# A layer norm applied on GpSimd in another form, and routing weights normalised in the expert stage

## The edit

There are two parts. On GpSimd the norm is applied as `x * rstd + shift` with `shift = -mean * rstd`, in place of `(x - mean) * rstd`; so `neg` and `shift` are now worked out for all columns of a group, also in the last three groups, which had none. On VectorE the router no longer sums, inverts and scales the picked scores: it stores the picked scores as they are. The expert stage sums the 32 stored scores of each gathered row and inverts the sum (`weight_sum`, once for each expert), the factor `wscale` goes into the square of the hidden values, and the inverse into the last product.

```diff
             def norm(c, cols):
-                first = slice(max(cols.start, J), cols.stop)
-                with_first = cols.stop > J
                 pool.tensor_scalar(ve[:, cols], mv[c % 2][:, cols, 1], EPS, None, op0=ALU.add).then_inc(norm_self, 1)
+                wait(pool, rstd_ready, norms[0])
+                pool.tensor_scalar(neg[:, cols], mv[c % 2][:, cols, 0], -1.0, None, op0=ALU.mult).then_inc(norm_self, 1)
                 norms[0] += 1
-                if with_first:
-                    wait(pool, rstd_ready, norms[1])
-                    pool.tensor_scalar(neg[:, first], mv[c % 2][:, first, 0], -1.0, None, op0=ALU.mult).then_inc(norm_self, 1)
...
-                power = pool.tensor_tensor(rstd[c % 2][:, cols], ve[:, cols], minus_half[:, cols], ALU.pow)
...
+                pool.wait_ge(norm_self, 3 * norms[0] - 1)
+                pool.tensor_tensor(rstd[c % 2][:, cols], ve[:, cols], minus_half[:, cols], ALU.pow).then_inc(norm_self, 1)
+                pool.wait_ge(norm_self, 3 * norms[0])
+                pool.tensor_tensor(shift[c % 2][:, cols], neg[:, cols], rstd[c % 2][:, cols], ALU.mult).then_inc(rstd_ready, 1)
...
-                    last = pool.tensor_scalar(rows[b % ROWS_RING][:, j, 0:D], rows_all[:, b * J + j, :], mv[b % 2][:, j, 0:1],
-                                              rstd[b % 2][:, j:j + 1], op0=ALU.subtract, op1=ALU.mult)
+                    last = pool.tensor_scalar(rows[b % ROWS_RING][:, j, 0:D], rows_all[:, b * J + j, :], rstd[b % 2][:, j:j + 1],
+                                              shift[b % 2][:, j:j + 1], op0=ALU.mult, op1=ALU.add)
...
-                do(V.scalar_tensor_tensor(picked[:, :, :], exp_out[:, :, 0:E], BIG / 2, sc[:, :, :], op0=ALU.is_ge, op1=ALU.mult))
-                do(V.tensor_reduce(pick_sum[:, :], picked[:, :, :], AX.X, ALU.add))
-                do(V.tensor_scalar(pick_sum[:, :], pick_sum[:, :], 1e-20, None, op0=ALU.add))
-                do(V.reciprocal(pick_inv[:, :], pick_sum[:, :]))
-                V.scalar_tensor_tensor(rows[b % ROWS_RING][:, :, D:ROW], picked[:, :, :], wscale[:, 0:1],
-                                       pick_inv[:, :].unsqueeze(2).to_broadcast([P, J, E]), op0=ALU.mult,
+                V.scalar_tensor_tensor(rows[b % ROWS_RING][:, :, D:ROW], exp_out[:, :, 0:E], BIG / 2, sc[:, :, :], op0=ALU.is_ge,
                                        op1=ALU.mult).then_inc(routed, 1)
...
-                V.tensor_tensor(h_e[r % 2][:, :], relu_e[:, :], relu_e[:, :], ALU.mult).then_inc(he_ready, 1)
+                V.scalar_tensor_tensor(h_e[r % 2][:, :], relu_e[:, :], wscale[:, 0:1], relu_e[:, :], op0=ALU.mult,
+                                       op1=ALU.mult).then_inc(he_ready, 1)
+
+            def weight_sum(e, r):
+
+                do(V.tensor_reduce(pick_sum[:, :], xe[r % RING][:, D:ROW], AX.X, ALU.add))
+                do(V.tensor_scalar(pick_sum[:, :], pick_sum[:, :], 1e-20, None, op0=ALU.add))
+                own.mark(V.reciprocal(pick_inv[:, r % RING:r % RING + 1], pick_sum[:, :]))
 
             def weigh(e, r):
                 dve.wait_ge(ye_in_psum, e + 1)
+                own.wait()
...
-                V.tensor_scalar(y_e[r % RING][:, :], bank[6][:, 0:D], xe[r % RING][:, D + e:D + e + 1], None,
-                                op0=ALU.mult).then_inc(ye_ready, 1)
+                V.tensor_scalar(y_e[r % RING][:, :], bank[6][:, 0:D], xe[r % RING][:, D + e:D + e + 1], pick_inv[:, r % RING:r % RING + 1],
+                                op0=ALU.mult, op1=ALU.mult).then_inc(ye_ready, 1)
 
             copy_rows_T(0, 0)
+            weight_sum(0, 0)
             for e in range(E + 1):
                 if e < E:
                     hidden(e, e)
                     if e + 1 < E:
                         copy_rows_T(e + 1, e + 1)
+                        weight_sum(e + 1, e + 1)
                     weigh(e, e)
```

More of the change, by code:

```diff
@@ L113, in gated_xattn_moe_block @@
         exp_out = sb("exp_out", [P, J, E + K])
-        picked = sb("picked", [P, J, E])
-        pick_sum = sb("pick_sum", [P, J])
-        pick_inv = sb("pick_inv", [P, J])
+        pick_sum = sb("pick_sum", [P, 1])
+        pick_inv = sb("pick_inv", [P, RING])
         sel_all = sb("sel_all", [P, TILES + 1, E], bf16)
@@ L375, in norm @@
             def norm(c, cols):
-                first = slice(max(cols.start, J), cols.stop)
-                with_first = cols.stop > J
                 pool.tensor_scalar(ve[:, cols], mv[c % 2][:, cols, 1], EPS, None, op0=ALU.add).then_inc(norm_self, 1)
+                wait(pool, rstd_ready, norms[0])
+                pool.tensor_scalar(neg[:, cols], mv[c % 2][:, cols, 0], -1.0, None, op0=ALU.mult).then_inc(norm_self, 1)
                 norms[0] += 1
-                if with_first:
-                    wait(pool, rstd_ready, norms[1])
-                    pool.tensor_scalar(neg[:, first], mv[c % 2][:, first, 0], -1.0, None, op0=ALU.mult).then_inc(norm_self, 1)
-                    norms[0] += 1
-                pool.wait_ge(norm_self, norms[0])
-                power = pool.tensor_tensor(rstd[c % 2][:, cols], ve[:, cols], minus_half[:, cols], ALU.pow)
[L388 to L395, removed]
+                pool.wait_ge(norm_self, 3 * norms[0] - 1)
+                pool.tensor_tensor(rstd[c % 2][:, cols], ve[:, cols], minus_half[:, cols], ALU.pow).then_inc(norm_self, 1)
+                pool.wait_ge(norm_self, 3 * norms[0])
+                pool.tensor_tensor(shift[c % 2][:, cols], neg[:, cols], rstd[c % 2][:, cols], ALU.mult).then_inc(rstd_ready, 1)
             def norm_apply(b):
@@ L401, in norm_apply @@
                 for j in range(J):
-                    last = pool.tensor_scalar(rows[b % ROWS_RING][:, j, 0:D], rows_all[:, b * J + j, :], mv[b % 2][:, j, 0:1],
-                                              rstd[b % 2][:, j:j + 1], op0=ALU.subtract, op1=ALU.mult)
+                    last = pool.tensor_scalar(rows[b % ROWS_RING][:, j, 0:D], rows_all[:, b * J + j, :], rstd[b % 2][:, j:j + 1],
+                                              shift[b % 2][:, j:j + 1], op0=ALU.mult, op1=ALU.add)
                 last.then_inc(xn_ready, 1)
-            norms = [0, 0]
+            norms = [0]
             pool.wait_ge(stats1_ready, 1)
```

## The program it belongs to

```python
def _layernorm(x, axis=-1, eps=1e-05):
    m = jnp.mean(x, axis=axis, keepdims=True)
    v = jnp.var(x, axis=axis, keepdims=True)
    return (x - m) / jnp.sqrt(v + eps)

scores = jax.nn.sigmoid(flat @ gate_w.T)
topk_idx, topk_w = route_tokens(scores, bias_corr)   # weights: the picked scores,
#   topk_w / (topk_w.sum(-1, keepdims=True) + 1e-20), times SCALE = 2.5
h = relu2(jnp.einsum('ecd,ehd->ech', xe, up_w))      # relu2(x) = relu(x) ** 2
ye = jnp.einsum('ech,edh->ecd', h, down_w)
routed = (gathered ye * topk_w).sum over the 4 picks
shared = relu2(hidden_states @ shared_up_w.T) @ shared_down_w.T
x = x + tanh(g_xattn) * attention(_layernorm(x), ctx, ctx)
x = x + tanh(g_ffn) * (routed + shared)(_layernorm(x))
```

## The kernel as it stood

| what | before |
|---|---|
| time, median of 3 runs | 306.47 us (304.76 to 309.34) |
| time of the profiled execution | 306.32 us |
| span in its profile | 304.6 us |
| TensorE (PE) matmul busy | 245.6 us (81%) |
| VectorE (DVE) busy | 165.6 us (54%) |
| ScalarE (ACT) busy | 130.1 us (43%) |
| GpSimd (POOL) busy | 163.7 us (54%) |

### Its profile

One profiled execution on the slowest core, in us unless ns is written; L12 is line 12 of the kernel. 1 busy time (PEld: TensorE's weight loads), 2 busy tenths in 40 slices (PEclk: granted clock), 3 DMA queues, 4 the chain that ended last, 5 costly groups with the idle time before them and its releaser, 6 DMA issues.

```text
span 304.6 us, 4671 instructions
## 1 busy us (share of the span) xinstructions
PE 245.6 (81%) x1513; PEld 185.9 (61%) x1513; DVE 165.6 (54%) x680; ACT 130.1 (43%) x231; POOL 163.7 (54%) x169
## 2 busy tenths in 40 slices
PE   0795697979778898979978888898897899999830
PEld 0452464646445564777757777686786698888620
DVE  3264258798984876857756344544543545263110
ACT  2876154556564634444863233133223315463410
POOL 4418644546291826610156877778877786346110
PEclk9998597999997999979999999999999999999985
DMA  6978161939574632160624777868786875499994
GB/s 197 393 306 289 49 199 46 322 110 311 194 229 148 208 128 89 64 232 9 208 79 112 153 180 162 161 157 181 153 185 163 167 171 90 55 356 238 220 198 73
DMA packets 36919, 53.19 MB, mean 175 GB/s; under 512 B 3104, under 2 KB 28320, under 8 KB 36896
## 3 DMA queue, kind: packets, MB, share of 16 engines
q1 hardware_dynamic: 26528, 39.79, 40.1%
q0 software_dynamic: 10368, 13.11, 25.9%
HBM read 30.98 MB, written 21.91 MB: 174 GB/s over the span
## 4 chain that ended last, share of the span: by engine, by line
PE 51%; POOL 16%; issue 14%; DMA 9%; ACT 4%; DVE 3%; SPq 1%; POOLq 0%; DVEq 0%
PE psum L639 11%; PE psum L651 11%; PE psum L755 9%; PE psum L746 9%; POOL xe L443 6%; PE psum L671 5%; DMA second_sum<-y_e,tok_id 4%; PE psum L662 4%; POOL out L450 4%; POOL second_sum L450 3%; DMA xe<-tok_rows,tok_id 3%; ACT sig_all L620 2%; POOL rows L402 2%; DMA gin<-gates 1%; DVE stats L873 1%
## 5 line engine op out<-in xcount | busy, mean ns | idle before, releaser
L755 PE MATMUL psum<-sdT,hT 128*128 128x256 f32 x256 | 59.2, 381 | 1.3 <-ACT hT L542 1.3
L746 PE MATMUL psum<-xs,su 128*128 128x512 f32 x192 | 52.1, 414 | 1.3 <-ACT relu_h L537 1.3
L755 PEld LDWEIGHTS psum<-sdT,hT 128*128 128x128 f32 x256 | 47.2, 190 | 7.5 <-ACT hT L542 1.8
L443 POOL DMA_INDIRECT xe<-tok_rows,tok_id x32 | 33.7, 1053 | 30.0 <-DVE tok_id L1019 20.5
L639 PE MATMUL psum<-c,q 64*128 64x256 f32 x256 | 39.5, 433 | 9.6 <-ACT q L486 9.6
L556 ACT ACTIVATE rows_all<-psum,tg 128x256 f32<-128x256 f32 x32 | 15.2, 475 | 60.4 <-PE psum L755 60.4
L746 PEld LDWEIGHTS psum<-xs,su 128*128 128x128 f32 x192 | 35.4, 193 | 8.8 <-ACT relu_h L537 1.7
L402 POOL TENSOR_SCALAR rows<-rows_all,mv,rstd 128x256 f32<-128x256 f32 x32 | 39.3, 1239 | 0.9
L1041 DVE TENSOR_SCALAR y_e<-psum,xe 128x256 f32<-128x256 f32 x32 | 15.5, 484 | 43.9 <-PE psum L790 42.5
L494 ACT ACTIVATE sig_all<-psum 128x1024 f32<-128x1024 f32 x32 | 32.7, 1022 | 14.6 <-PE psum L639 13.6
L651 PE MATMUL psum<-sig_all,ct 128*64 128x256 f32 x256 | 37.9, 420 | 0.0
(11 more groups left out here) (100 smaller groups left out, 360.1 us busy)
## 6 DMA issues: line engine op xcount, KB each, us to landing
ct<-expert_w SPq DMA_DIRECT2D x32, 256.0 KB, 3.2
tok_rows<-rows SPq DMA_DIRECT2D x8, 576.0 KB, 3.8
ct<-ctx_cols SPq DMA_DIRECT2D x8, 512.0 KB, 5.4
out<-rows_all SPq DMA_DIRECT2D x8, 512.0 KB, 4.7
second_sum<-zeros SPq DMA_DIRECT2D x8, 512.0 KB, 5.8
out<-rows_all POOLq DMA_DIRECT2D x8, 512.0 KB, 13.7
rows_all<-x SPq DMA_DIRECT2D x7, 512.0 KB, 6.6
c<-ctx_rows SPq DMA_DIRECT2D x7, 512.0 KB, 5.4
```

Of the source, the lines that this page charges most:

```text
L443: pool.indirect_dma_start(xe[e % RING][:, :], None, tok_rows, bass.IndirectOffsetOnAxis(ap=tok_id[:, e:e + 1], axis=0)).then_inc(gathered[ ...
L746: last = nc.tensor.matmul(bank[c % 2][:, :], su2[a][:, dc, c * P:c * P + P], rows_part, start=(i == 0), stop=(i == 3 * DC - 1))
L755: last = nc.tensor.matmul(bank[2 + j % 2][:, 0:D], hT[:, c, j * P:j * P + P], sdT[:, c, :], start=(c == 0), stop=(c == HC - 1))
```

## Timing with the edit

The edit saved 5.8% of the run time.

The changed kernel takes 287.63 us (median of 4 executions, 285.82 to 289.88), the kernel before 307.9 us beside it (304.76 to 310.57). The ratio is 0.9415, with a 95% interval from 0.9263 to 0.9567: 20 us faster by the two medians, 18 by the ratio, far outside the range that was given. Executions of one and the same kernel differ by up to 3%, the slower ones at a lower granted clock of TensorE (the kernel before took 301.54 us at a clock of 0.971 and 310.7 us at 0.948), and the ratios and intervals compare the faster executions only. The granted clock is given as a share of full speed.

What follows compares the result with a forecast made beforehand. The prediction took TensorE in the attention stage to be bound by each group's norm. It summed -2.5 us (VectorE router) and +1.6 us (GpSimd operations), application and expert stage at nothing, to about -1 us: 305 us, range 295 to 309.

Steps and rivals of the forecast that it cites:

- The price of the new pair: GpSimd norm application, attention stage: multiply-and-add taken as equal to subtract-and-multiply, 1.21 us a tile, so no saving.
- largest doubt: Price of multiply-and-add on GpSimd: at half the time, 2.4 us a group, some 10 us in all, about 296 us.
- What that would bring: Half-price application on GpSimd: some 10 us in all, capped by TensorE's idle waits and by VectorE.
- seven stands with 14.1 us in all: Attention stage: TensorE's transposes idle seven times, 14.1 us together, each until GpSimd finishes four norm applications.
- That TensorE is bound by the norm of each group: Attention stage: transposes wait for GpSimd's norm; whatever makes the normed rows earlier comes off the time.
- -2.5 us from the shorter router on VectorE: Router end, one operation for five: residual and norm statistics start earlier, 0.5 us in five groups.
- The 0.6 us of delay: VectorE, one group: the residual at 66.65 waited for the router by about 0.6 us.
- +1.6 us for the additional small operations on GpSimd: Last three groups: one more negation and product, about 0.25 us each, some 0.55 us a group.
- The added VectorE work in the expert stage costs nothing, or little: Three small operations per expert, about 0.6 us, fall into VectorE's wait for the second matmul, 1.3 us each.
- The slower end, 310 us through this work: Expert stage: added VectorE work delays weighted rows, scatters and gathers by 0.15 us an expert, 5 us, so 310 us.

## Afterwards

### Why the prediction was wrong

The kernel became 18 us (by the ratio) to 20 us (by the medians) faster. The main cause: on GpSimd a two-step operation on 128x256 fp32 takes 1.24 us with a subtraction in it and 0.56 us with an addition. Four of them lie, for each of 8 groups, between the statistics and the transposes at which TensorE stands idle (the stands, below). With only the norm part of the change the kernel took 290.3 us, with only the weights part 307.2, beside 306.0 before; and with the cheap form carried out twice in the changed kernel it went back to 303.3 us.

- **The price of the new pair: the step that failed.** The prediction took multiply-and-add as equal to subtract-and-multiply, on the ground that both have two arithmetic steps on the same shape; no row of the profile before bore on that. So the saving of the new form stood in its sum at nothing. A group's application fell from 4.85 us to 2.2 us. The prediction named this as its largest doubt. The Trainium skill ("GPSIMD Engine Reference", section 3.1) gives 769 ns for 512 elements as a best case on this engine, for a tight unrolled loop without branching on the data; an estimate from it is 0.38 us for the 256 elements here. The measured 0.56 us lies above that, and the 1.24 us at more than three times it.
- **What that would bring: also mis-sized.** For half the price the prediction allowed some 10 us, capped by the stands and by VectorE. The prediction read seven stands with 14.1 us in all and left out the first, the longest, of 6.2 us. The stands alone gave 14.5 us (20.3 to 5.8): the full 2.7 us of four cheaper applications at the first, and 11.8 of 14.1 us at the others. Counting for each stand the smaller of its length and 2.7 us gives an estimate of 16.6 us, so VectorE took little off: it was busy 20.7 of 23.3 us from 35.7 to 59 us of the changed kernel, and TensorE was busy 22.7 of them.
- **The clock: left out.** Behind four of the eight stands of the kernel before TensorE ran at half rate for a while (eight matmuls in 1.98 us in place of 1.08), in the attention stage of the changed kernel nowhere. The same matmuls took 245.6 us before and 237.9 us after, so 7.7 us came back besides the stands, and the sum had no term for it. With the cheap form twice they took 246.2 us again. These are single traces, and the size varies: the mean granted clock was 0.944 to 0.971 in 13 executions of the kernel before and 0.971 to 0.982 in 4 of the changed one. An estimate from it (what is missing of the full clock, times the span) is 13.0 us lost on average before and 7.0 after, so 6 us come back.
- **That TensorE is bound by the norm of each group: right.** All gain lay in the attention stage, in the stands at the transposes and in the matmul time behind them; every kernel that was run fits. From the first attention matmul to the first expert transpose the changed kernel is 22.3 us shorter, 14.5 us of stands and 8.1 us of matmul time, less 0.3 us of other waits; the kernel with the norm part alone is 17.1 us shorter there, by 12.5 and 4.9, less 0.3.
- **-2.5 us from the shorter router on VectorE: wrong in size.** With the weights part alone the stretch from the first attention matmul to the first expert transpose was 0.4 us shorter and the time no better. VectorE was done earlier and then waited longer for the second attention matmul (1.82 us in place of 0.71 in one group), which TensorE runs behind the transposes. The 0.6 us of delay that the prediction read in one group was there and came off, but in another group VectorE had already waited 0.71 us for TensorE and nothing was gained. Of the stands only one became clearly shorter, from 2.44 to 2.12 us. Together with the norm part it may be worth something: the stands are 5.8 us with both parts and 7.8 us with the norm part alone, but the two times' intervals overlap, so this stays open.
- **+1.6 us for the additional small operations on GpSimd: not to be seen.** They are there (a negation of 0.23 us and a product of 0.21 us), but the groups that had none before (the last three) had their stands of 1.65, 0.90 and 1.96 us removed altogether, so the operations lie in slack.
- **The added VectorE work in the expert stage costs nothing, or little: right.** From the first expert transpose to the start of the last long run of shared-expert matmuls it took 104.7 us before and 105.1 us after, while VectorE's busy time in that stretch rose from 49.5 to 65.1 us. It went into the wait for the second expert matmul, which fell from 42.5 to 22.1 us. The slower end, 310 us through this work, did not come.

Of the 22.3 us, about 2 us are missing at the end: the part from the first expert transpose on is 2.2 us longer. TensorE and the final adds are not the reason, as from the start of that last run of matmuls to the issue of the last store it took 32.8 us in both. From that issue to the end of the span it took 10.6 us before and 12.4 us after, and 11.9 to 12.6 us in the four other kernels that were run. Why the last store ended sooner in the trace of the kernel before stays open.

### What to carry to other kernels

The same shape and the same number of steps did not mean the same price on GpSimd: 1.24 us with a subtraction and 0.56 us with an addition. Before taking a form as equal, measure it by itself. Four forms side by side in one kernel, one for each tile, gave all prices in one trace. And when TensorE stands idle at regular places, count what may happen to the clock behind the stand: the matmul time of the whole kernel told of it here, 245.6 against 237.9 us for the same instructions. Work taken off an engine that waits for the limiting one mostly turned into waiting here.

### What the runs showed of the hardware

- GpSimd's scalar operation on 128x256 fp32 with two per-partition operands: 1236 ns for subtract then multiply, 1227 ns for multiply then subtract, 558 ns for add then multiply, 559 ns for multiply then add. The addition is 2.2 ns an element, the subtraction 4.8. A plain difference of two tensors of 1024 elements took 2.35 us there, 2.3 ns an element, so it is not every subtraction on GpSimd that is dear. Other shapes, one-step forms and other types were not tried.
- The same first stand of 3.49 us was followed by half-rate matmuls in the kernel with the norm part alone (eight of the second attention matmuls, `pv`, in 1.98 us) and by full-rate ones in the changed kernel (1.08 us). Stands of other lengths show no order either: half-rate matmuls stood behind one of 1.75 us, with the cheap form twice, and none behind one of 2.44 us, in the kernel before. So a difference in matmul time as small as that of these two traces (241.0 against 237.9 us) need not come from the stands' length.
- GpSimd's addition of eps, on 128x8 or 128x4 elements, took 0.23 to 0.26 us in most groups and 1.12 to 1.14 us in two groups of every kernel that was traced, the kernel before among them. In all twelve cases it started 0.16 to 0.18 us after VectorE began a subtraction of two tensors. One of them, in the changed kernel:

```profile
71.56 1.19 DVE L243 TENSOR_TENSOR xs<-xt_all,xs 128x1024 fp32r<-128x1024 f32 x1
...
71.73 1.12 POOL L377 TENSOR_SCALAR ve<-mv 128x8 f32<-128x8 f32 x1 [7.12 <-DVE mv L880]
```

  It ends just when VectorE's does (72.85 and 72.75 us), and it lies on the path to the transposes, where the stand of 1.46 us is the longest that is left but the first. The Trainium skill ("GPSIMD Engine Reference", section 1) says that GpSimd's access to SBUF is shared with VectorE, with contention when VectorE has two inputs there; the traces agree in these twelve places. They are the same two groups in each kernel, and no run here moved one of the two operations, so the cause is argued and not shown.
